# An attention and feed-forward block on eight cores: the last group's inverse roots move from GpSimd to ScalarE and VectorE

## The chip, the cores and the metric

One Trainium2 chip, all 8 cores, each with the same program on its own eighth of the batch. The metric is the device time in microseconds of the slowest core.

## What is computed

The reference, cut to what matters (b = 64 graphs, n = 128 nodes, d = 384, 8 heads, d_ff = 1536, fp32):

```python
q, k, v = (split_heads(x @ w + b) for w, b in ((wq, bq), (wk, bk), (wv, bv)))
attn = softmax(q @ k.T * dh**-0.5 + adj)
x1 = rmsnorm(x + (attn @ v) @ wo + bo, alpha1, gamma1)        # eps 1e-6
ff = silu(x1 @ w1 + b1) @ w2 + b2
x2 = rmsnorm(x1 + ff, alpha2, gamma2)                         # x*rsqrt(mean(x*x)+eps)*alpha+gamma
return layernorm(x + x2)                                      # (y-m)/sqrt(var+1e-5)
```

## The kernel before

Each core has 8 graphs. They are taken as 4 groups of 2 tiles; a tile is one graph, 128 tokens on the partitions. Every fp32 product is made of three fp32r products (high and low parts), so the weights and the activations are split into `_hi` and `_lo` tiles. The engines run side by side on different groups, and each engine has its order of steps written out by hand (`TENSOR_ORDER`, `SCALAR_ORDER`, `VECTOR_ORDER`, `GPSIMD_ORDER`, `SYNC_ORDER`; an entry `z.3:1` is step `z` of group 3, tile 1). An engine executes its list in order, and semaphores bind the steps of different engines, so a step whose input is late holds up all that stands behind it in its list.

The steps that matter here are those after the second feed-forward product (`down`), for group 3:

- `x1_b2` (GpSimd, L1076) adds `b2` to `x1`, and `add_gamma2` (GpSimd, L1082) adds `gamma2` to the copy of `x` for both tiles at once.
- `last.3:1` (VectorE, L977, L978, L980) copies the identity to `ident_r` and `x1_b2` of the last tile to `last_hi`, and forms `last_lo`. TensorE adds these two to the last tile's `down` sum with two extra matmuls (L692), ahead of its last two pairs of blocks, so that the last tile's residual is already in PSUM.
- `y2` (VectorE): for tile 0 the residual sum (L998) and the product with `alpha2` (L1001); for the last tile only the product with `alpha2` (L987), ahead of which a small instruction adds eps to the mean square (L984).
- `squares2` (ScalarE, L800, for the last tile L795) squares and sums; the sum arrives by a separate accumulator read.
- `rstd2` (GpSimd, L1098) raises the mean square to the power -0.5.
- `z` (VectorE): L1009 scales and adds the residual, L1013 and L1015 give mean and variance, L1017 adds eps.
- `rstd3` (GpSimd, L1105) raises that to the power -0.5, `out` (VectorE, L1021) normalizes, SyncE stores the tile (L478) and waits for the stores at the end (L499).

L785 and L789 are the feed-forward's ScalarE steps, L737 the softmax's exponential, L807 the first weight copies, L855 a constant's memset, L909 the softmax's reciprocal of 4 sums, L509 a helper that issues nearly all matmuls, L133 the end of the block.

Of the kernel before, what the change touches and what calls it, by code (L numbers as in the profile page):

```python
# [5 lines left out]
P = 128  # L6
F32 = mybir.dt.float32
F32R = mybir.dt.float32r
ALU = mybir.AluOpType
ACT = mybir.ActivationFunctionType  # L10
# [5 lines left out]
TILES = 2  # L16
RMS_EPS = 1e-6
LN_EPS = 1e-5
# [37 lines left out]
    silu.0:7-8 exp.2:6-7 squares1.1:0-1 silu.0:9-10 ctxT_hi.2:0 silu.0:11 exp.3:0 x1T_hi.1:0-1 exp.3:1-3 silu.1:0-1  # L56
    squares2.0:0 silu.1:2-3 squares2.0:1 ctxT_hi.2:1 silu.1:4-11 squares1.2:0 ctxT_hi.3:0 exp.3:4-7 squares1.2:1
    x1T_hi.2:0 squares2.1:0 x1T_hi.2:1 squares2.1:1 silu.2:0-2 ctxT_hi.3:1 silu.2:3-9 squares1.3:0 silu.2:10-11
    squares1.3:1 squares2.2:0 x1T_hi.3:0-1 squares2.2:1 silu.3:0-11 squares2.3:0-1
"""  # L60
VECTOR_ORDER = """
    xT_split.1:0 v.0:0 add_adj.0:0 max.0:0 add_adj.0:1 max.0:1 xT_split.2:0 norm.0:0-1 v.0:1 w_lo.0:2 add_adj.0:2
# [15 lines left out]
    residual1.3:1 hidden.2:11 hidden_hi.2:10-11 hidden_lo.2:10 out.1:1 x1_scaled.3:0 y2.2:0 x1_scaled.3:1 x1.3:0-1  # L78
    z.2:0 x1T_lo.3:0-1 y2.2:1 hidden.3:0 hidden_hi.3:0 z.2:1 hidden.3:1-2 hidden_hi.3:1-2 hidden.3:3-4 hidden_hi.3:3-4
    hidden.3:5 hidden_hi.3:5 hidden.3:6 hidden_hi.3:6 hidden.3:7-8 hidden_hi.3:7-8 hidden_lo.3:8 hidden.3:9  # L80
    hidden_hi.3:9 hidden.3:10 hidden_lo.3:9 hidden.3:11 hidden_hi.3:10-11 hidden_lo.3:10 out.2:0-1 last.3:1 y2.3:0
    z.3:0 y2.3:1 z.3:1 out.3:0-1
"""
GPSIMD_ORDER = """
    w_lo.0:1 w_lo.0:0 add_bo.0:0 w_lo.0:7 rstd1.0:0-1 x1_b2.0:0-1 add_gamma2.0:0 add_bo.1:0 hidden_lo.0:0-7
    hidden_lo.0:11 rstd1.1:0-1 hidden_lo.1:0-1 rstd2.0:0 hidden_lo.1:2 rstd2.0:1 hidden_lo.1:3 x1_b2.1:0-1 rstd3.0:0-1
    hidden_lo.1:4-7 add_bo.2:0 hidden_lo.1:11 rstd1.2:0-1 add_gamma2.1:0 rstd2.1:0 x1_b2.2:0 rstd2.1:1 x1_b2.2:1
    rstd3.1:0-1 hidden_lo.2:0-2 add_bo.3:0 hidden_lo.2:3-7 hidden_lo.2:11 rstd1.3:0-1 add_gamma2.2:0 rstd2.2:0
    x1_b2.3:0 rstd3.2:0 rstd2.2:1 hidden_lo.3:0-7 rstd3.2:1 hidden_lo.3:11 x1_b2.3:1 rstd2.3:0 add_gamma2.3:0
    rstd3.3:0 rstd2.3:1 rstd3.3:1  # L90
"""


# [11 lines left out]
def build(nc, xT_d, x_d, adj_d, watt_d, w1_d, w2_d, cols_d, rows_d, ident_d, out_d):  # L105
    G = x_d.shape[0]
# [10 lines left out]
    QK = 2 * KD  # L117
# [15 lines left out]
    with ExitStack() as ctx:  # L133

        def sb(name, shape, dt=F32):
            return ctx.enter_context(nc.sbuf_tensor(name, shape, dt))

        def signal(name, n=1):
            return Signal(ctx.enter_context(nc.semaphore(name)), n)
# [9 lines left out]
        ident = sb("ident", [P, P])  # L149
# [9 lines left out]
        x1_b2 = sb("x1_b2", [P, TILES, D])  # L159
        y2 = sb("y2", [P, TILES, D + 1])  # L160
# [17 lines left out]
        x1T_hi = sb("x1T_hi", [P, KD, NT], F32R)  # L178
        x1T_lo = sb("x1T_lo", [P, KD, NT], F32R)
        minus_half = sb("minus_half", [P, 1])  # L180

        mean_square = sb("mean_square", [P, 2, TILES])
        rstd = sb("rstd", [P, 2, TILES])
        moments = sb("moments", [P, TILES, 2])
        rstd3 = sb("rstd3", [P, TILES, 2])
# [34 lines left out]
        qk_done = signal("qk_done", QK)  # L220
        v_done = signal("v_done", TILES)
# [19 lines left out]
        squares2_done = signal("squares2_done", TILES)  # L241
# [24 lines left out]
        moments_done = signal("moments_done", TILES)  # L266
        eps3_added = signal("eps3_added", TILES)
        last_residual_hi_done = signal("last_residual_hi_done")
        last_residual_split = signal("last_residual_split")
        last_eps_added = signal("last_eps_added")  # L270
        out_ready = signal("out_ready", TILES)


# [3 lines left out]
        x1_b2_done = signal("x1_b2_done", TILES)  # L277
        rstd1_done = signal("rstd1_done", TILES)
        rstd2_done = signal("rstd2_done", TILES)
        rstd3_done = signal("rstd3_done", TILES)  # L280

        def row(name):
            return rows[:, ROW_NAMES.index(name), :]
# [4 lines left out]
        def plain(ap):  # L288

            return ap.bitcast(F32)  # L290
# [5 lines left out]
        LAST = (G - 1, TILES - 1)  # L296
        flat_hi, flat_lo = (a[:, :, :].rearrange("p k n -> p (k n)") for a in (xT_hi, xT_lo))
        last_hi, last_lo, ident_r = flat_hi[:, 0:D], flat_lo[:, 0:D], flat_hi[:, D : D + P]
# [81 lines left out]
        def bank(*tile):  # L380
            return psum[:, bank_of[tile], :]
# [327 lines left out]
        def _(act):  # L709
# [67 lines left out]
            def silu_parts(g, f):  # L777
# [10 lines left out]
                act.wait_ge(half_z_done.sem, half_z_done.at(g, f + 1))  # L788
                nc.scalar.activation(hT[:, f % RING, :], half_z[:, f % RING, :], ACT.Tanh).then_inc(tanh_done.sem, 1)  # L789

            def squares2(g, t):
                if (g, t) == LAST:
                    act.wait_ge(down_done.sem, down_done.at(g, t + 1))
                    act.wait_ge(out_stored[t].sem, out_stored[t].at(g - 1, 16))
                    nc.scalar.activation(  # L795
                        y2[:, t, 0:D], bank("down", g, t)[:, 0:D], ACT.Square, scale=D**-0.5, accum_out=mean_square[:, 1, t : t + 1]
                    ).then_inc(squares2_done.sem, 1)
                    return
                act.wait_ge(y2_done.sem, y2_done.at(g, t + 1))
                nc.scalar.activation(  # L800
                    bank("down", g, t)[:, 0 : D + 1], y2[:, t, :], ACT.Square, scale=D**-0.5, accum_out=mean_square[:, 1, t : t + 1]
                ).then_inc(squares2_done.sem, 1)

            for half in range(2):
                act.wait_ge(first_qk_in[half].sem, 16)
# [7 lines left out]
            def split_next_hi(_, n):  # L813
                split_hi(*LATE_PIECES[n])

            steps = {
                "w_hi": split_next_hi, "qk": evacuate_qk, "exp": exponentials, "probsT": evacuate_probsT,
                "ctxT_hi": context_hi, "squares1": squares1, "x1T_hi": x1T_high, "silu": silu_parts, "squares2": squares2,
            }
            for name, g, n, _ in in_order(SCALAR_ORDER):  # L820
                steps[name](g, n)
# [2 lines left out]
        def _(dve):  # L824
# [28 lines left out]

            def prepare_constants():
                nc.vector.memset(minus_half[:, :], -0.5)  # L855
                nc.vector.memset(x1[:, :, D:], (D * RMS_EPS) ** 0.5)
                dve.wait_ge(cols_in.sem, 16)
                nc.vector.tensor_scalar(cols_scaled[:, 0:KD], cols[:, 0:KD], SCALE, None, ALU.mult)
                nc.vector.tensor_scalar(cols_scaled[:, KD:], cols[:, col_at["b1"] : col_at["b1"] + KF], 0.5, None, ALU.mult).then_inc(consts_ready.sem, 1)
# [111 lines left out]
                ).then_inc(hT_lo_by_dve.sem, 1)  # L971

            def split_last_residual(g, t):
                dve.wait_ge(x1_b2_done.sem, x1_b2_done.at(g, t + 1))
                dve.wait_ge(qk_done.sem, qk_done.at(g, QK))
                dve.wait_ge(v_done.sem, v_done.at(g, TILES))
                nc.vector.tensor_copy(ident_r, ident[:, :])  # L977
                nc.vector.tensor_copy(last_hi, x1_b2[:, t, :]).then_inc(last_residual_hi_done.sem, 1)  # L978
                dve.wait_ge(last_residual_hi_done.sem, 1)
                nc.vector.tensor_tensor(last_lo, x1_b2[:, t, :], plain(last_hi), ALU.subtract).then_inc(last_residual_split.sem, 1)  # L980

            def last_residual2(g, t):
                dve.wait_ge(squares2_done.sem, squares2_done.at(g, t + 1))
                nc.vector.tensor_scalar(  # L984
                    mean_square[:, 1, t : t + 1], mean_square[:, 1, t : t + 1], RMS_EPS, None, ALU.add
                ).then_inc(last_eps_added.sem, 1)
                nc.vector.tensor_tensor(x1_b2[:, t, :], bank("down", g, t)[:, 0:D], row("alpha2"), ALU.mult).then_inc(y2_scaled.sem, 1)  # L987

            def residual2(g, t):
# [12 lines left out]

            def residual3(g, t):

                dve.wait_ge(rstd2_done.sem, rstd2_done.at(g, t + 1))
                dve.wait_ge(y2_scaled.sem, y2_scaled.at(g, t + 1))
                if t == 0:
                    dve.wait_ge(x_gamma2_done.sem, x_gamma2_done.at(g, 1))
                nc.vector.scalar_tensor_tensor(  # L1009
                    y2[:, t, 0:D], x1_b2[:, t, :], rstd[:, 1, t : t + 1], x_gamma2[:, t, :], ALU.mult, ALU.add  # L1010
                ).then_inc(z_done.sem, 1)
                dve.wait_ge(z_done.sem, z_done.at(g, t + 1))
                nc.vector.bn_stats(bn[:, :], y2[:, t, 0:D]).then_inc(bn_done.sem, 1)  # L1013
                dve.wait_ge(bn_done.sem, bn_done.at(g, t + 1))
                nc.vector.bn_aggr(moments[:, t, :], bn[:, :]).then_inc(moments_done.sem, 1)  # L1015
                dve.wait_ge(moments_done.sem, moments_done.at(g, t + 1))
                nc.vector.tensor_scalar(rstd3[:, t, 0:1], moments[:, t, 1:2], LN_EPS, None, ALU.add).then_inc(eps3_added.sem, 1)  # L1017

            def layernorm(g, t):
                dve.wait_ge(rstd3_done.sem, rstd3_done.at(g, t + 1))  # L1020
                nc.vector.tensor_scalar(  # L1021
                    y2[:, t, 0:D], y2[:, t, 0:D], moments[:, t, 0:1], rstd3[:, t, 1:2], ALU.subtract, ALU.mult
                ).then_inc(out_ready.sem, 1)
# [26 lines left out]
        def _(pool):  # L1050
# [40 lines left out]

            def inverse_rms(g, t, norm, squares_done, rstd_done):

                if (g, t, norm) == (*LAST, 1):
                    pool.wait_ge(last_eps_added.sem, 1)
                else:
                    pool.wait_ge(squares_done.sem, squares_done.at(g, t + 1))
                nc.gpsimd.tensor_tensor(  # L1098
                    rstd[:, norm, t : t + 1], mean_square[:, norm, t : t + 1], minus_half[:, :], ALU.pow
                ).then_inc(rstd_done.sem, 1)  # L1100
# [11 lines left out]
            def inverse_rms1(g, t):  # L1112
                inverse_rms(g, t, 0, squares1_done, rstd1_done)
# [74 lines left out]
```

## Time and profile before

| | |
|---|---|
| median of 3 runs | 196.3 us (195.49 to 198.47) |
| the profiled execution, its own time | 194.35 us |
| span of its slowest core (core 5) | 192.6 us |
| spans of its cores | 190.6 to 192.6 us |
| mean granted TensorE clock by core | 0.988 to 0.996 |

The span runs from the first to the last instruction of a core. The profiled execution's own time is 1.75 us longer than its longest span: that part lies outside the span. All rows in this document are of core 5 unless said otherwise.

### The profile page before, as it was taken

The numbers are of one execution on the slowest core, as the hardware profiler recorded it, in microseconds if no ns is written. First come the engines' busy times: TensorE is split into PE (matmuls) and PEld (weight loads), VectorE is DVE, ScalarE is ACT, GpSimd is POOL, SyncE is SP. The second block draws the span as 40 slices with busy tenths as digits, with TensorE's granted clock in tenths as the row PEclk, the third lists the DMA queues.
The fourth block names the chain that finished last, engine by engine and source line by source line (L and its number), as shares of the span: only waits on it lengthen the run. The fifth ranks groups of instructions, "written<-read, shape, count | busy, mean of one in ns | idle before, by whom it ended". The sixth has DMA issues, their size and how long they took to land.

```text
span 192.6 us, 3904 instructions; the slowest of 8 cores (190.6 to 192.6 us)
## 1 busy us (share of the span) xinstructions
PE 182.2 (95%) x1418; PEld 176.7 (92%) x1418; DVE 153.0 (79%) x324; ACT 107.8 (56%) x315; POOL 73.4 (38%) x84
## 2 busy tenths in 40 slices
PE   7698999999999999999999999999999999999950
PEld 7698899998999999989999999999999999999950
DVE  1285589899999887997889999889597785688653
ACT  3254589883993965980776557336547225664110
POOL 2000202030715464503009962144873752474431
PEclk9999999999999999999999999999999999999996
DMA  5967896999340423015003410334204100200202
GB/s 106 238 184 223 168 303 219 284 203 334 121 139 24 123 56 77 2 26 134 0 2 72 104 42 3 63 121 109 85 6 124 56 4 0 82 3 0 82 0 82
DMA packets 12147, 19.27 MB, mean 100 GB/s; under 512 B 1504, under 2 KB 9952, under 8 KB 12128
## 3 DMA queue, kind: packets, MB, share of 16 engines
q1 hardware_dynamic: 12128, 19.02, 35.6%
q8 instruction: 11, 0.18, 0.4%
q14 instruction: 8, 0.07, 0.1%
HBM read 13.77 MB, written 1.57 MB: 80 GB/s over the span
## 4 chain that ended last, share of the span: by engine, by line
PE 88%; DMA 5%; ACT 1%; issue 1%; SPq 1%; DVE 0%; POOLq 0%; POOL 0%; ACTq 0%
PE psum L509 74%; PE psum L632 4%; PE psum L606 4%; DMA xT<-xT_in 4%; PE psum L558 2%; PE psum L616 2%; DMA qkT_last<-qkT 2%; PE psum L655 1%; ACT qkT L731 1%; POOLq L133 0%; SPq L425 0%; POOL rstd L1098 0%; ACT y L795 0%; DVE y L1021 0%; SPq L487 0%
## 5 line engine op out<-in xcount | busy, mean ns | idle before, releaser
L509 PE MATMUL psum<-x1T_hi,w_hi 128*128 128x256 f32 x162 | 45.5, 281 | 0.0
L509 PE MATMUL psum<-x1T_hi,w_lo 128*128 128x256 f32 x162 | 45.2, 279 | 0.0
L509 PE MATMUL psum<-x1T_lo,w_hi 128*128 128x256 f32 x162 | 45.2, 279 | 0.0
L1088 POOL TENSOR_TENSOR hT_lo<-hT,hT_hi 128x256 fp32r<-128x256 f32 x36 | 28.9, 815 | 41.3 <-DVE hT_hi L965 41.3
L509 PE MATMUL psum<-w_hi,hT_hi 128*128 128x384 f32 x96 | 32.9, 342 | 0.0
L785 ACT ACTIVATE half_z<-psum,cols_scaled 128x256 f32<-128x256 f32 x48 | 22.7, 472 | 17.8 <-POOL hT_lo L1088 10.5
L509 PE MATMUL psum<-w_hi,hT_lo 128*128 128x384 f32 x96 | 32.3, 336 | 0.0
L509 PE MATMUL psum<-w_lo,hT_hi 128*128 128x384 f32 x96 | 32.2, 336 | 0.0
L737 ACT ACTIVATE probs<-probs,neg_max 128x128 f32<-128x128 f32 x64 | 25.0, 395 | 10.9 <-DVE neg_max L895 10.8
L509 PEld LDWEIGHTS psum<-x1T_hi,w_hi 128*128 128x128 f32 x162 | 30.4, 188 | 0.3 <-issue 0.2
L957 DVE SCALAR_TENSOR_TENSOR hT<-hT,half_z 128x256 f32<-128x256 f32 x48 | 23.7, 509 | 8.9 <-ACT hT L789 8.6
L509 PEld LDWEIGHTS psum<-x1T_hi,w_lo 128*128 128x128 f32 x162 | 30.5, 188 | 0.0
L509 PEld LDWEIGHTS psum<-x1T_lo,w_hi 128*128 128x128 f32 x162 | 30.3, 187 | 0.0
L789 ACT ACTIVATE hT<-half_z 128x256 f32<-128x256 f32 x48 | 20.2, 420 | 1.5
L1054 POOL TENSOR_TENSOR w_lo<-stage,w_hi 128x384 fp32r<-128x384 f32 (+1 forms) x3 | 5.5, 1839 | 34.3 <-ACT w_hi L713 19.0
L509 PEld LDWEIGHTS psum<-w_hi,hT_hi 128*128 128x128 f32 x96 | 18.0, 188 | 0.4 <-issue 0.2
L509 PEld LDWEIGHTS psum<-w_lo,hT_hi 128*128 128x128 f32 x96 | 18.1, 188 | 0.0
L509 PEld LDWEIGHTS psum<-w_hi,hT_lo 128*128 128x128 f32 x96 | 18.0, 188 | 0.0
L965 DVE CAST hT_hi<-hT 128x256 fp32r<-128x256 f32 x48 | 15.6, 354 | 0.3
L850 DVE TENSOR_TENSOR w_lo<-stage,w_hi 128x1536 fp32r<-128x1536 f32 (+2 forms) x12 | 13.7, 1155 | 2.3 <-ACT w_hi L807 2.3
L1098 POOL TENSOR_TENSOR rstd<-mean_square,minus_half 128x1 f32<-128x1 f32 x16 | 9.9, 624 | 13.6 <-ACT psum L763 7.2
L713 ACT CAST w_hi<-stage 128x384 fp32r<-128x384 f32 (+2 forms) x12 | 11.4, 969 | 5.0 <-DMA stage<-watt_in 3.7
(105 smaller groups left out, 388.2 us busy)
## 6 DMA issues: line engine op xcount, KB each, us to landing
stage<-w_in SPq DMA_DIRECT2D x6, 768.0 KB, 8.7
probsT<-probs SPq DMA_DIRECT2D x16, 128.0 KB, 2.8
stage<-watt_in SPq DMA_DIRECT2D x8, 192.0 KB, 6.3
x<-x_in SPq DMA_DIRECT2D x4, 384.0 KB, 4.1
x_gamma<-x_in SPq DMA_DIRECT2D x4, 384.0 KB, 3.5
out<-y SPq DMA_DIRECT2D x8, 192.0 KB, 1.9
xT<-xT_in SPq DMA_DIRECT2D x3, 384.0 KB, 5.2
rows<-rows_in SPq DMA_DIRECT2D x1, 960.0 KB, 12.2
```

The lines of the kernel that those rows point to most:

```text
L509: done = nc.tensor.matmul(out, left[a](step), right[b](step), start=first and n == 0 and m == 0, stop=last and n == len(steps) - 1 and m == 2,
L606: done = nc.tensor.matmul(bank("scores", g, t, odd)[:, tokens(c)], q, k, start=True, stop=True)
L632: done = nc.tensor.matmul(bank("context", g, t)[64 * odd : 64 * (odd + 1), tokens(c)], v[:, t, h, :], probsT[:, :, odd * HALF + c, :], sta ...
L713: nc.scalar.copy(w_hi[:, unit, at], stage[:, unit % STAGES, at]).then_inc(hi_done[name, k].sem, 1)
L737: done = nc.scalar.activation(probs_of(g, slice(j, j + 1)), probs_of(g, slice(j, j + 1)), ACT.Exp, bias=neg_max[:, j : j + 1], accum_out=e ...
L785: nc.scalar.activation(half_z[:, f % RING, :], bank("up", g, f)[:, 0:NT], ACT.Identity, bias=cols_scaled[:, KD + f : KD + f + 1], scale=0. ...
L789: nc.scalar.activation(hT[:, f % RING, :], half_z[:, f % RING, :], ACT.Tanh).then_inc(tanh_done.sem, 1)
L850: nc.vector.tensor_tensor(w_lo[:, unit, at], stage[:, unit % STAGES, at], plain(w_hi[:, unit, at]), ALU.subtract).then_inc(lo_done[name, k ...
L957: nc.vector.scalar_tensor_tensor(hT[:, f % RING, :], hT[:, f % RING, :], 1.0, half_z[:, f % RING, :], ALU.add, ALU.mult).then_inc(hT_done. ...
L965: nc.vector.tensor_copy(hT_hi[:, f, :], hT[:, f % RING, :]).then_inc(hT_hi_done.sem, 1)
L1088: nc.gpsimd.tensor_tensor(hT_lo[:, f, :], hT[:, f % RING, :], plain(hT_hi[:, f, :]), ALU.subtract).then_inc(hT_lo_by_pool.sem, 1)
L1098: nc.gpsimd.tensor_tensor(rstd[:, norm, t : t + 1], mean_square[:, norm, t : t + 1], minus_half[:, :], ALU.pow).then_inc(rstd_done.sem, 1)
```

## The change

For group 3 alone, both inverse roots of both tiles are taken as ScalarE's square root, with eps as its bias, and VectorE's reciprocal; the other groups keep GpSimd's power. A ScalarE root on a dummy operand stands after the last feed-forward step, ahead of the first square of group 3 (step `table`). The copies to `ident_r` and `last_hi` go to ScalarE (step `last_hi`). VectorE's last steps are reordered: `y2.3:0` now stands ahead of `last.3:1`, and `out.3:0` ahead of `y2.3:1`. GpSimd's list ends with `add_gamma2.3:0`, with no power ahead of it. Two small memsets of the two eps values are added to `prepare_constants`.

```diff
 SCALAR_ORDER
-    squares1.3:1 squares2.2:0 x1T_hi.3:0-1 squares2.2:1 silu.3:0-11 squares2.3:0-1
+    squares1.3:1 squares2.2:0 x1T_hi.3:0-1 squares2.2:1 silu.3:0-11 last_hi.3:1 table.3:0
+    squares2.3:0 root3.3:0 squares2.3:1 root3.3:1
 VECTOR_ORDER
-    ... out.2:0-1 last.3:1 y2.3:0 z.3:0 y2.3:1 z.3:1 out.3:0-1
+    ... out.2:0-1 y2.3:0 last.3:1 z.3:0 out.3:0 y2.3:1 z.3:1 out.3:1
 GPSIMD_ORDER
-    ... x1_b2.3:1 rstd2.3:0 add_gamma2.3:0 rstd3.3:0 rstd2.3:1 rstd3.3:1
+    ... x1_b2.3:1 add_gamma2.3:0
+            def last_residual_hi(g, t):
+                act.wait_ge(qk_done.sem, qk_done.at(g, QK))
+                act.wait_ge(v_done.sem, v_done.at(g, TILES))
+                nc.scalar.copy(ident_r, ident[:, :])
+                act.wait_ge(x1_b2_done.sem, x1_b2_done.at(g, t + 1))
+                nc.scalar.copy(last_hi, x1_b2[:, t, :]).then_inc(last_residual_hi_done.sem, 1)
+            def load_root_table(_, t):
+                nc.scalar.activation(root[:, 0, t : t + 1], last_eps[:, 0:1], ACT.Sqrt)
+            def last_root2(t):
+                act.wait_ge(squares2_done.sem, squares2_done.at(G - 1, t + 1))
+                nc.scalar.activation(
+                    root[:, 0, t : t + 1], mean_square[:, 1, t : t + 1], ACT.Sqrt,
+                    bias=last_eps[:, 0:1] if t == TILES - 1 else 0.0,
+                ).then_inc(last_root2_done.sem, 1)
+            def last_root3(_, t):
+                act.wait_ge(moments_done.sem, moments_done.at(G - 1, t + 1))
+                nc.scalar.activation(
+                    root[:, 1, t : t + 1], moments[:, t, 1:2], ACT.Sqrt, bias=last_eps[:, 1:2]
+                ).then_inc(last_root3_done.sem, 1)
 squares2: calls last_root2(t) behind it for group 3
 prepare_constants:
+                nc.vector.memset(last_eps[:, 0:1], RMS_EPS)
+                nc.vector.memset(last_eps[:, 1:2], LN_EPS)
 split_last_residual: the two copies and their waits are gone, the subtraction stays
 last_residual2:
-                nc.vector.tensor_scalar(
-                    mean_square[:, 1, t : t + 1], mean_square[:, 1, t : t + 1], RMS_EPS, None, ALU.add
-                ).then_inc(last_eps_added.sem, 1)
 residual3:
-                dve.wait_ge(rstd2_done.sem, rstd2_done.at(g, t + 1))
+                if g == G - 1:
+                    dve.wait_ge(last_root2_done.sem, t + 1)
+                    nc.vector.reciprocal(rstd[:, 1, t : t + 1], root[:, 0, t : t + 1]).then_inc(last_rstd2_done.sem, 1)
+                    dve.wait_ge(last_rstd2_done.sem, t + 1)
...
+                if g == G - 1:
+                    return
                 dve.wait_ge(moments_done.sem, moments_done.at(g, t + 1))
                 nc.vector.tensor_scalar(rstd3[:, t, 0:1], moments[:, t, 1:2], LN_EPS, None, ALU.add).then_inc(eps3_added.sem, 1)
 layernorm:
-                dve.wait_ge(rstd3_done.sem, rstd3_done.at(g, t + 1))
+                if g == G - 1:
+                    dve.wait_ge(last_root3_done.sem, t + 1)
+                    nc.vector.reciprocal(rstd3[:, t, 1:2], root[:, 1, t : t + 1]).then_inc(last_rstd3_done.sem, 1)
+                    dve.wait_ge(last_rstd3_done.sem, t + 1)
```

## Rows read from the trace of the kernel before

**Rows 1.** The page: its first line and part 1, busy time by engine.

```profile
span 192.6 us, 3904 instructions; the slowest of 8 cores (190.6 to 192.6 us)
PE 182.2 (95%) x1418; PEld 176.7 (92%) x1418; DVE 153.0 (79%) x324; ACT 107.8 (56%) x315; POOL 73.4 (38%) x84
```

**Rows 2.** Timeline of TensorE's end (start us, us, engine, line, operation).

```profile
183.19 0.35 PE L692 MATMUL psum<-xT_hi 128*128 128x384 f32 x1
...
185.46 0.34 PE L509 MATMUL psum<-w_hi,hT_lo 128*128 128x384 f32 x1
```

**Rows 3.** The chain that ended last, from 186 us on.

```profile
187.23 1.70 issue
188.93 0.76 POOLq L133
```

**Rows 4.** Timeline of ScalarE from 175 us on (idle before, its releaser in brackets).

```profile
175.04 0.48 ACT L785 ACTIVATE half_z<-psum,cols_scaled 128x256 f32<-128x256 f32 x1
175.55 0.42 ACT L789 ACTIVATE hT<-half_z 128x256 f32<-128x256 f32 x1
180.61 0.50 ACT L800 ACTIVATE psum<-y 128x385 f32<-128x385 f32 x1 [4.64 <-DVE y L998]
...
185.83 0.49 ACT L795 ACTIVATE y<-psum 128x384 f32<-128x384 f32 x1 [4.60 <-PE psum L509]
186.22 0.20 ACT L795 ACTIVATION_READ_ACCUMULATOR y<-psum 128x1 f32 x1
```

**Rows 5.** Timeline of VectorE in the tail.

```profile
183.82 0.62 DVE L1009 SCALAR_TENSOR_TENSOR y<-x_b,rstd,x_gamma 128x384 f32<-128x384 f32 x1 [2.64 <-POOL x_gamma L1082]
...
186.45 0.15 DVE L984 TENSOR_SCALAR mean_square<-mean_square 128x1 f32<-128x1 f32 x1 [1.00 <-ACT y L795]
186.52 0.55 DVE L987 TENSOR_TENSOR x_b<-psum,rows 128x384 f32<-128x384 f32 x1
187.26 0.62 DVE L1009 SCALAR_TENSOR_TENSOR y<-x_b,rstd,x_gamma 128x384 f32<-128x384 f32 x1 [0.20 <-POOL rstd L1098]
...
188.51 0.18 DVE L1015 BATCH_NORM_AGGREGATE moments<-bn 128x2 f32<-128x6 f32 x1
188.73 0.15 DVE L1017 TENSOR_SCALAR rstd<-moments 128x1 f32<-128x1 f32 x1
...
189.71 0.48 DVE L1021 TENSOR_SCALAR y<-y,moments,rstd 128x384 f32<-128x384 f32 x1 [0.44 <-POOL rstd L1105]
```

**Rows 6.** Timeline of GpSimd from 177 us on.

```profile
177.73 1.12 POOL L1076 TENSOR_TENSOR x_b<-x,rows 128x384 f32<-128x384 f32 x1
...
181.83 1.85 POOL L1082 TENSOR_TENSOR x_gamma<-x_gamma,rows 128x768 f32<-128x768 f32 x1
...
186.68 0.55 POOL L1098 TENSOR_TENSOR rstd<-mean_square,minus_half 128x1 f32<-128x1 f32 x1 [0.61 <-DVE mean_square L984]
188.96 0.71 POOL L1105 TENSOR_TENSOR rstd<-rstd,minus_half 128x1 f32<-128x1 f32 x1 [1.74 <-DVE rstd L1017]
```

**Rows 7.** The stores: SyncE's timeline, and the page's DMA issues.

```profile
189.30 1.26 SPq L478 DMA_DIRECT2D out<-y  x2
...
out<-y SPq DMA_DIRECT2D x8, 192.0 KB, 1.9
```

**Rows 8.** Groups of ScalarE instructions (busy us, mean ns of one).

```profile
L737 ACT ACTIVATE probs<-probs,neg_max 128x128 f32<-128x128 f32 x64 | 25.0, 395 | 10.9 <-DVE neg_max L895 10.8
...
L807 ACT ACT_TABLE_LOAD x1 | 1.3, 1283 | 0.7 <-PEq L1181 0.7
L807 ACT CAST w_hi<-stage 128x384 fp32r<-128x384 f32 x2 | 1.0, 513 | 3.8 <-DMA stage<-watt_in 3.8
```

**Rows 9.** Groups of VectorE instructions by form: the reciprocal.

```profile
L909 DVE RECIPROCAL inv_sum<-exp_sum 128x4 f32<-128x4 f32 x16 | 2.8, 172 | 0.2
```

**Rows 10.** Timeline of VectorE at 180 us: the first tile's residual sum.

```profile
180.02 0.56 DVE L998 TENSOR_TENSOR y<-psum,x_b 128x384 f32<-128x384 f32 x1
```

**Rows 11.** Timeline of VectorE near the start: a memset in `prepare_constants`.

```profile
13.31 0.06 DVE L855 MEMSET minus_half<- 128x1 f32 x1
```

More of the change, by code:

```diff
@@ L80 @@
     hidden.3:5 hidden_hi.3:5 hidden.3:6 hidden_hi.3:6 hidden.3:7-8 hidden_hi.3:7-8 hidden_lo.3:8 hidden.3:9
-    hidden_hi.3:9 hidden.3:10 hidden_lo.3:9 hidden.3:11 hidden_hi.3:10-11 hidden_lo.3:10 out.2:0-1 last.3:1 y2.3:0
-    z.3:0 y2.3:1 z.3:1 out.3:0-1
+    hidden_hi.3:9 hidden.3:10 hidden_lo.3:9 hidden.3:11 hidden_hi.3:10-11 hidden_lo.3:10 out.2:0-1 y2.3:0 last.3:1
+    z.3:0 out.3:0 y2.3:1 z.3:1 out.3:1
 """
@@ L88 @@
     rstd3.1:0-1 hidden_lo.2:0-2 add_bo.3:0 hidden_lo.2:3-7 hidden_lo.2:11 rstd1.3:0-1 add_gamma2.2:0 rstd2.2:0
-    x1_b2.3:0 rstd3.2:0 rstd2.2:1 hidden_lo.3:0-7 rstd3.2:1 hidden_lo.3:11 x1_b2.3:1 rstd2.3:0 add_gamma2.3:0
-    rstd3.3:0 rstd2.3:1 rstd3.3:1
+    x1_b2.3:0 rstd3.2:0 rstd2.2:1 hidden_lo.3:0-7 rstd3.2:1 hidden_lo.3:11 x1_b2.3:1 add_gamma2.3:0
 """
@@ L180, in build @@
         minus_half = sb("minus_half", [P, 1])
+        last_eps = sb("last_eps", [P, 2])
+        root = sb("root", [P, 2, TILES])
         mean_square = sb("mean_square", [P, 2, TILES])
@@ L269, in build @@
         last_residual_split = signal("last_residual_split")
-        last_eps_added = signal("last_eps_added")
+        last_root2_done = signal("last_root2_done", TILES)
+        last_root3_done = signal("last_root3_done", TILES)
+        last_rstd2_done = signal("last_rstd2_done", TILES)
+        last_rstd3_done = signal("last_rstd3_done", TILES)
         out_ready = signal("out_ready", TILES)
@@ L797, in squares2 @@
                     ).then_inc(squares2_done.sem, 1)
-                    return
+                    return last_root2(t)
                 act.wait_ge(y2_done.sem, y2_done.at(g, t + 1))
@@ L802, in squares2 @@
                 ).then_inc(squares2_done.sem, 1)
+                if g == G - 1:
+                    last_root2(t)
             for half in range(2):
@@ L817, in _ @@
                 "w_hi": split_next_hi, "qk": evacuate_qk, "exp": exponentials, "probsT": evacuate_probsT,
-                "ctxT_hi": context_hi, "squares1": squares1, "x1T_hi": x1T_high, "silu": silu_parts, "squares2": squares2,
+                "ctxT_hi": context_hi, "squares1": squares1, "x1T_hi": x1T_high, "silu": silu_parts, "squares2": squares2, "root3": last_root3,
+                "last_hi": last_residual_hi, "table": load_root_table,
             }
@@ L973, in split_last_residual @@
             def split_last_residual(g, t):
[L974 to L978, printed above, removed]
                 dve.wait_ge(last_residual_hi_done.sem, 1)
@@ L1003, in residual3 @@
             def residual3(g, t):
-                dve.wait_ge(rstd2_done.sem, rstd2_done.at(g, t + 1))
+                if g == G - 1:
+                    dve.wait_ge(last_root2_done.sem, t + 1)
+                    nc.vector.reciprocal(rstd[:, 1, t : t + 1], root[:, 0, t : t + 1]).then_inc(last_rstd2_done.sem, 1)
+                    dve.wait_ge(last_rstd2_done.sem, t + 1)
+                else:
+                    dve.wait_ge(rstd2_done.sem, rstd2_done.at(g, t + 1))
                 dve.wait_ge(y2_scaled.sem, y2_scaled.at(g, t + 1))
@@ L1019, in layernorm @@
             def layernorm(g, t):
-                dve.wait_ge(rstd3_done.sem, rstd3_done.at(g, t + 1))
+                if g == G - 1:
+                    dve.wait_ge(last_root3_done.sem, t + 1)
+                    nc.vector.reciprocal(rstd3[:, t, 1:2], root[:, 1, t : t + 1]).then_inc(last_rstd3_done.sem, 1)
+                    dve.wait_ge(last_rstd3_done.sem, t + 1)
+                else:
+                    dve.wait_ge(rstd3_done.sem, rstd3_done.at(g, t + 1))
                 nc.vector.tensor_scalar(
@@ L1092, in inverse_rms @@
             def inverse_rms(g, t, norm, squares_done, rstd_done):
[L1094 to L1097, printed above, removed]
+                pool.wait_ge(squares_done.sem, squares_done.at(g, t + 1))
                 nc.gpsimd.tensor_tensor(
```

## The prediction

> **What bounds the kernel now.** I read the page first, for where an edit of a few small instructions could count at all. TensorE is busy 182.2 of 192.6 us, VectorE 153.0 and GpSimd 73.4 [rows 1]: over nearly the whole span matmuls set the pace, and an edit of the other engines is hidden unless it holds TensorE up. Then TensorE's own end: its last matmul starts at 185.46 and lasts 0.34, so it is done at 185.80 [rows 2]. What follows, 6.8 us to the end of the span, is a serial tail in which TensorE has nothing to do. The change touches only group 3's last steps, so the tail is where it can pay, and the stretch from about 176 to 185.8 us is where it can do harm.
>
> The chain of waits names the two stages of the tail badly: it calls 1.70 us from 187.23 "issue" and 0.76 us from 188.93 "POOLq" [rows 3]. Read against the engines' timelines these are VectorE's normalization steps and GpSimd's second power. The tail of the slowest core in order:
>
> - ScalarE squares 185.83 and reads its sum until 186.42 [rows 4].
> - VectorE adds eps at 186.45, GpSimd takes the power 186.68 to 187.23 [rows 5, 6]. Meanwhile VectorE multiplies by `alpha2`, 186.52 to 187.07 [rows 5].
> - VectorE starts `z` at 187.26 and has mean and variance at 188.51 + 0.18 = 188.69, adds eps at 188.73 (0.15), GpSimd takes the power 188.96 to 189.67, VectorE normalizes 189.71 to 190.19 [rows 5, 6].
> - SyncE issues the last store; a store lands 1.9 us after its issue [rows 7], and the span ends at 192.6.
>
> **The change, part by part.**
>
> *The first root in the tail.* Between the read sum (186.42) and `z` (187.26) there are 0.84 us now. A ScalarE root of 128x1 stands nowhere in this trace. From below its nearest row is the accumulator read, 0.20 [rows 4]; from above the exponential of 128x128 with a bias column, 0.395 [rows 8]. Two ScalarE operations of 384 and of 256 elements take 0.513 and 0.42 [rows 8, 4], 0.73 ns an element, and 0.395 less 128 x 0.73 ns is 0.30: I take 0.30, an estimate. A ScalarE step that waits for ScalarE's own signal starts 0.03 after it (175.04 + 0.48 to 175.55 [rows 4]), and VectorE starts 0.03 after ScalarE (186.42 to 186.45). So the root is ready at 186.42 + 0.03 + 0.30 = 186.75. VectorE isn't: with the eps addition gone it starts the `alpha2` product at 186.45 rather than 186.52, and is in it until 187.00. The reciprocal takes 0.17 (128x4 [rows 9]) and may start about 0.07 ahead of the end of the one before, as the product does now behind the eps addition (186.45 + 0.15 against 186.52); it ends at 187.10, and behind its own signal, 0.04, `z` starts at 187.14. **Gain 0.12**, and not more: the `alpha2` product is what ends last here, and the root could take up to about 0.45 with no effect.
>
> *The second root.* From mean and variance (188.69) to the normalization (189.71) there are 1.02 us now: an addition, a power of 0.71 and three changes of hand. After: 0.03 to ScalarE, 0.30 root with eps as bias, 0.03 to VectorE, 0.17 reciprocal, 0.04 for its signal: 0.57. Nothing else runs beside it. **Gain 0.45**; with the root at 0.20 it is 0.55, at 0.395 it is 0.36. From the other side, if ScalarE after 2 us of idleness took as long as GpSimd's power (0.71) the gain would be 0.04.
>
> *The stores.* Now `out.3:0` ends just ahead of the last tile's, and the two stores are issued within 1.26 us [rows 7]. After, the first goes out some 4.5 us before the last. A store takes 1.9 us to land in the median of eight, most of which stood alone, so being alone buys nothing: 0.
>
> *The copies and the table on ScalarE.* ScalarE is idle from 175.97 to 180.61 [rows 4]. The identity copy (128x128, at most 0.395) fits at once. `last_hi` must wait for `x1_b2`, done at 177.73 + 1.12 = 178.85 [rows 6]; it runs 178.88 to 179.39 at 0.51. The trace has one table load, 1.283 us [rows 8], and no instruction between it and the next ones that shows a further cost. So the table is in at 180.67 and the dummy root done at 180.97. The first tile's square, which started at 180.61, then starts at 180.97: it is held up 0.36 us. Behind that: the square and its read 0.59, as the last tile's (185.83 to 186.42), root 0.03 + 0.30, reciprocal and hops 0.24, `z` at 182.13. From there to mean and variance it is 1.43 (187.26 to 188.69), so 183.56; the root at 183.89, the normalization 184.13 to 184.61. Cover: ScalarE's critical square of the last tile, now queued behind `root3.3:0`, is due at 185.83, 1.94 us after; VectorE's `y2.3:1`, now queued behind `out.3:0`, is due at 186.45, 1.84 us after. **Cost 0** under that cover, and all that exceeds it would count in full.
>
> What a switch of table costs is the one figure on which a rule speaks against the change. The Trainium skill, page "ScalarE: Activation LUTs", section "What ACT_TABLE_LOAD costs", gives a load of about 1283 ns, which the row here has to the nanosecond, and adds about 1380 ns of drain, 2.66 us in all for every switch to another set. By the page the chain above would be 1.38 us later and the cover 0.46 us rather than 1.84; the sum would be the same.
>
> *`gamma2` and GpSimd.* The addition of `gamma2` (1.85) stood behind a power and started at 181.83; it held the first tile's `z` back until 183.82 [rows 6, 5]. It can now start at 178.85 and is done at 180.70, ahead of `z` at 182.13: the stall goes, and the square's chain is late next. That is what makes room for `out.3:0` ahead of `y2.3:1`. It isn't on the path, so worth 0 by itself.
>
> *The low part of the last residual.* TensorE waits for `last_lo` at 183.19 [rows 2]. VectorE does it now behind `y2.3:0`, whose first operation started at 180.02 [rows 10] and can't start later than that now; two operations of 0.56 and 0.60 and the subtraction of 0.56 end by about 181.8. Cover 1.4 us, cost 0.
>
> *Two memsets at the start*, 0.06 each [rows 11], between operations that run into one another: 0.02, at most 0.12 if they delay the splits of the weights.
>
> **The sum:** 0.12 + 0.45 - 0.02 = 0.55 us. The span goes from 192.6 to 192.05 and the profiled execution from 194.35 to 193.8. The median shown, 196.3, is 1.95 above that execution; a constant gain carries over, so I expect 195.7. Bounds from the unknown terms: a gain of 0.0 (a slow root, late memsets) to 0.7.
>
> **Rivals.**
>
> 1. *The root on ScalarE is no quicker than the power.* Against: every ScalarE row of 128x256 or less is under 0.5 us. For: no row of 128x1 with a bias column, straight after idleness. Then only the dropped eps addition and the hops are gained, 0 to 0.25: 196.2.
>
> 2. *A table is switched in the tail.* One load serves copy, identity, exponential, tanh and square in this trace; whether square lies beside root in the set that is loaded, no row tells. If not, the last tile's root needs a load behind its square: 186.42 to 187.70, the root until 188.03, reciprocal and hops 0.24, `z` at 188.27, 1.01 later than now; the 0.45 of the second root remains, with 0.02 for the memsets, so 0.6 slower: 196.9. If the load for the square, too, is only made when TensorE has finished, 1.28 more: 198.2. It decides from the first switch that lies behind 185.80, and it is the mechanism on the other side. By the page's 2.66 us a switch the two would be 198.3 and 200.9.
>
> 3. *The first tile's chain holds up the last tile's.* It is now ahead of it in ScalarE's and VectorE's lists. It decides from 1.84 us of delay, for instance if `last_hi` on ScalarE or the table waited for something that I don't see. Each us beyond is a us of time: with a delay of 3 us, 0.6 slower, 196.9.
>
> **How the numbers follow.** Forecast 0.78 (195.7), rival 1 0.12 (196.2), rival 2 0.06 (196.9 to 198.2), rival 3 0.04 (196.9). The likely terms span only 195.6 to 196.9; the executions shown, from 194.35 to 198.47, spread more than that, so the range is mostly the spread of a median: 194.2 to 197.2, which takes in rivals 1 and 3 and the mild form of 2. Two per cent is 3.9 us, about what a measurement of this kernel can tell from no change, and nearly all cases lie within it: faster 0.01, same 0.97, slower 0.02 (the dear form of rival 2 with the spread of a measurement on top).
>
> **What would show it.** Right: one more table load between 179 and 181 us and none behind; `last_lo` well ahead of the two residual matmuls with no idle time of TensorE before them; ScalarE's roots near 0.3 us; `z` of the last tile 0.7 us after the read sum, with VectorE released by itself rather than by ScalarE; 0.57 us from mean and variance to the normalization; a tail of 6.2 us behind TensorE's last matmul rather than 6.8. Wrong: a table load behind 185.8, a root above 0.5 us, a wait of ScalarE's last square for anything but TensorE, or a TensorE that ends later than 185.8 relative to its start for a reason that the change brings.

## The result, and the profile after

The changed kernel takes 195.13 us (median of 19 runs), the kernel before, run beside it, 196.27 us (19 runs). The ratio is 0.9961, with a 95% interval of 0.9942 to 0.998: 0.8 us less, 0.4 to 1.1. The forecast was 0.55 us less and 195.7. Executions in a slower state of the chip (one of the changed kernel here, of 197.83 us) are left out of the ratios and the mean spans.

A gain of this size is hard to see in spans, since the ends of TensorE's work differ by 2.0 us before and 2.4 us after from core to core within one execution. The tail, from the end of TensorE's last matmul to the end of the span, is far steadier: before, it is 6.72 to 6.95 us over the eight cores, 6.80 in the median; after, 6.10 to 6.22, 6.17 in the median. All tails below are such medians of one profiled execution. The slowest core (core 7) ended later than before, at 193.0 us rather than 192.6, since its TensorE ended at 186.82 rather than 185.80:

```profile
184.22 0.35 PE L698 MATMUL psum<-xT_hi 128*128 128x384 f32 x1
...
186.48 0.34 PE L515 MATMUL psum<-w_hi,hT_lo 128*128 128x384 f32 x1
```

That the change isn't what moved this end is seen in the mean of the eight cores' spans, over all executions: when the changed kernel was timed again, this mean was 0.54 us less than that of the kernel before (standard error 0.08; 11 and 22 executions), nearly the whole gain of the tail. What lies ahead of the tail changed by some 0.1 us, hardly more than the error.

VectorE in the tail of the changed kernel (start us, us, engine, line, operation):

```profile
187.47 0.56 DVE L1017 TENSOR_TENSOR x_b<-psum,rows 128x384 f32<-128x384 f32 x1 [2.08 <-ACT y L828]
187.94 0.15 DVE L1037 RECIPROCAL rstd<-root 128x1 f32<-128x1 f32 x1
188.14 0.62 DVE L1044 SCALAR_TENSOR_TENSOR y<-x_b,rstd,x_gamma 128x384 f32<-128x384 f32 x1
...
189.39 0.18 DVE L1050 BATCH_NORM_AGGREGATE moments<-bn 128x2 f32<-128x6 f32 x1
189.93 0.16 DVE L1059 RECIPROCAL rstd<-root 128x1 f32<-128x1 f32 x1 [0.36 <-ACT root L820]
190.13 0.48 DVE L1063 TENSOR_SCALAR y<-y,moments,rstd 128x384 f32<-128x384 f32 x1
```

They answer to [rows 5]. The read sum is there at 187.43 (the last row but two of the next fence, 187.24 + 0.19), `z` starts at 188.14: 0.71 us against 0.84. The reciprocal has no idle time in brackets: it was not waiting for the root, but for VectorE's own product L1017, in which the root was hidden. From the aggregate's end, 189.57, to the normalization, 190.13, it is 0.56 us against 1.02; here the reciprocal does wait for the root (0.36).

ScalarE in the same stretch and ahead of it, as [rows 4]:

```profile
179.90 0.51 ACT L803 CAST xT_hi<-x_b 128x384 fp32r<-128x384 f32 x1 [2.72 <-POOL x_b L1118]
180.44 1.28 ACT L807 ACT_TABLE_LOAD   x1
181.73 0.20 ACT L807 ACTIVATE root<-last_eps 128x1 f32<-128x1 f32 x1
181.84 0.48 ACT L833 ACTIVATE psum<-y 128x385 f32<-128x385 f32 x1
...
184.37 0.29 ACT L820 ACTIVATE root<-moments,last_eps 128x1 f32<-128x1 f32 x1 [1.70 <-DVE moments L1050]
186.85 0.49 ACT L828 ACTIVATE y<-psum 128x384 f32<-128x384 f32 x1 [2.19 <-PE psum L515]
187.24 0.19 ACT L828 ACTIVATION_READ_ACCUMULATOR y<-psum 128x1 f32 x1
187.47 0.29 ACT L812 ACTIVATE root<-mean_square,last_eps 128x1 f32<-128x1 f32 x1
189.60 0.29 ACT L820 ACTIVATE root<-moments,last_eps 128x1 f32<-128x1 f32 x1 [1.84 <-DVE moments L1050]
```

One table load at 180.44 and none behind it, though a square stands between two roots: both are served by one load. The root takes 0.29 with a bias column and 0.20 with none. The last square waits for TensorE alone.

The first tile, on VectorE:

```profile
181.04 0.56 DVE L1028 TENSOR_TENSOR y<-psum,x_b 128x384 f32<-128x384 f32 x1 [0.95 <-DMA out<-y]
...
182.13 0.55 DVE L1013 TENSOR_TENSOR xT_lo<-x_b,xT_hi 128x384 fp32r<-128x384 f32 x1
...
184.90 0.48 DVE L1063 TENSOR_SCALAR y<-y,moments,rstd 128x384 f32<-128x384 f32 x1
```

`last_lo` is done at 182.68. TensorE's residual matmul, the first row of its fence above, starts at 184.22, 1.54 us later, and doesn't wait. `y2.3:0` starts 5.78 us ahead of TensorE's end, as before (180.02 against 185.80), though the copies no longer stand ahead of it: now it waits for the store of tile 0 of group 2 (the 0.95 in brackets), whose buffer it writes over. Before, the copies and the subtraction of `last.3:1` filled that gap to its end.

### The profile page after: what moved, and what is told of

It reads as the page before. It is cut to its first block, busy times and chain, and to the rows that moved or that the text cites. A ratio compares the mean times of both kernels' runs of the same rounds, so it can differ in the third digit from the quotient of the medians.

```text
span 193.0 us, 3909 instructions; the slowest of 8 cores (190.6 to 193.0 us)
## 1 busy us (share of the span) xinstructions
PE 182.6 (95%) x1418; PEld 176.8 (92%) x1418; DVE 152.4 (79%) x325; ACT 110.5 (57%) x323; POOL 71.4 (37%) x80
## 4 chain that ended last, share of the span: by engine, by line
PE 81%; DMA 10%; SPq 3%; ACT 3%; DVE 2%; issue 1%
PE psum L515 69%; DMA stage<-w_in 4%; DMA xT<-xT_in 4%; PE psum L638 4%; PE psum L612 3%; DMA qkT_last<-qkT 2%; PE psum L564 2%; PE psum L661 1%; PE psum L622 1%; SPq L431 1%; ACT qkT L737 1%; ACT w_hi L719 1%; DVE y L1044 0%; ACT y L828 0%; DVE bn L1048 0%
## 5 line engine op out<-in xcount | busy, mean ns | idle before, releaser
L995 DVE SCALAR_TENSOR_TENSOR hT<-hT,half_z 128x256 f32<-128x256 f32 x48 | 24.4, 525 | 9.9 <-ACT hT L795 9.7
L1003 DVE CAST hT_hi<-hT 128x256 fp32r<-128x256 f32 x48 | 13.9, 318 | 0.3
L515 PE MATMUL psum<-w_hi,ctxT 128*128 128x384 f32 x48 | 13.9, 343 | 0.0
```

Of the source, the lines that this page charges most:

```text
L515: done = nc.tensor.matmul(out, left[a](step), right[b](step), start=first and n == 0 and m == 0, stop=last and n == len(steps) - 1 and m == 2,
L995: nc.vector.scalar_tensor_tensor(hT[:, f % RING, :], hT[:, f % RING, :], 1.0, half_z[:, f % RING, :], ALU.add, ALU.mult).then_inc(hT_done. ...
L1003: nc.vector.tensor_copy(hT_hi[:, f, :], hT[:, f % RING, :]).then_inc(hT_hi_done.sem, 1)
```

## The experiments

All are judged by the tail, since one profiled execution fixes it to about 0.1 us while the timed ratios carry intervals of some 0.5%.

**The order without the roots.** The kernel before, with the new orders and the copies on ScalarE, but with GpSimd's power everywhere:

```diff
-    ... silu.3:0-11 squares2.3:0-1
+    ... silu.3:0-11 last_hi.3:1 squares2.3:0-1
-    ... out.2:0-1 last.3:1 y2.3:0 z.3:0 y2.3:1 z.3:1 out.3:0-1
+    ... out.2:0-1 y2.3:0 last.3:1 z.3:0 out.3:0 y2.3:1 z.3:1 out.3:1
-    ... x1_b2.3:1 rstd2.3:0 add_gamma2.3:0 ...
+    ... x1_b2.3:1 add_gamma2.3:0 rstd2.3:0 ...
```

> The kernel before with all that the change reorders (the two copies on ScalarE, gamma2 without a power ahead of it, out of tile 0 ahead of y2 of tile 1), but with GpSimd's power for every root and no root or second table on ScalarE. The measure is the tail, from the end of TensorE's last matmul to the end of the span: 6.8 us before, 6.2 in the changed kernel. Theory (the gain is the two roots alone): tail 6.8, ratio to before 1.000. Rival (the reordering gives part of it, the store of tile 0 out of the way of the last one): tail 6.5 or less, the two stores no longer beside each other, and landing sooner.

Tail 6.61, ratio 0.9978 (0.9957 to 0.9999). The reordering alone saves 0.19 us: the theory had nothing, the rival 0.3 or more by the stores, and neither was right. The row that differs from [rows 6] is the last tile's second power, 0.55 rather than 0.71:

```profile
190.16 0.55 POOL L1108 TENSOR_TENSOR rstd<-rstd,minus_half 128x1 f32<-128x1 f32 x1 [1.74 <-DVE rstd L1020]
```

**The order, with one step put back.** Only `out.3:0` goes back:

```diff
 orders_only
-    z.3:0 out.3:0 y2.3:1 z.3:1 out.3:1
+    z.3:0 y2.3:1 z.3:1 out.3:0-1
```

> The kernel orders_only with one edit: out.3:0 back behind z.3:1 in VectorE's list, so that VectorE normalizes tile 0 while GpSimd takes the last tile's second power. orders_only had a tail of 6.61 us against 6.80 of the kernel before, with powers of 0.55 us rather than 0.71. Theory (VectorE's normalization slows GpSimd's power beside it): the last power is 0.71 again, 1.02 us from the aggregate to the normalization rather than 0.86, tail 6.8. Rival (the 0.19 us come from the two stores being apart, or from the copies on ScalarE): the power stays at 0.55; with the stores beside each other again the time from the last normalization to the end grows, or nothing changes and the tail stays 6.6.

Tail 6.78, ratio 0.9994 (0.9962 to 1.0026). VectorE and GpSimd of this kernel, at the last power:

```profile
190.40 0.47 DVE L1024 TENSOR_SCALAR y<-y,moments,rstd 128x384 f32<-128x384 f32 x1
191.31 0.48 DVE L1024 TENSOR_SCALAR y<-y,moments,rstd 128x384 f32<-128x384 f32 x1 [0.44 <-POOL rstd L1108]
```

```profile
190.56 0.71 POOL L1108 TENSOR_TENSOR rstd<-rstd,minus_half 128x1 f32<-128x1 f32 x1 [1.74 <-DVE rstd L1020]
```

With the normalization of tile 0 (190.40 to 190.87) lying across its start, the power takes 0.71 again; 0.17 of the tail comes back with it. The other parts of the reordering (the copies on ScalarE, `gamma2` earlier) are worth the 0.02 that is left between 6.78 and 6.80, which is nothing at this precision. That this overlap is what the order removes is shown: one step moved, one row longer by 0.16. It isn't the store of tile 0, which moved with it: the DMA engines carry nothing until 191.6, and the power is done at 191.27.

The trace of the kernel before had this overlap, and others, in rows that the prediction doesn't use:

```profile
101.98 0.96 DVE L957 SCALAR_TENSOR_TENSOR hT<-hT,half_z 128x256 f32<-128x256 f32 x2
...
188.80 0.47 DVE L1021 TENSOR_SCALAR y<-y,moments,rstd 128x384 f32<-128x384 f32 x1
```

```profile
102.10 0.73 POOL L1098 TENSOR_TENSOR rstd<-mean_square,minus_half 128x1 f32<-128x1 f32 x1
```

The normalization at 188.80 lies across the start of the power of 0.71 at 188.96 [rows 6], and a power beside the feed-forward's product at L957, both of whose inputs are in SBUF, takes 0.73. But the power at 186.68 takes 0.55 though VectorE's product L987 runs beside it for 0.39 us [rows 5, 6]; that one reads one of its inputs from PSUM. So it is not any work of VectorE that slows the power. By which path it does so no run here tells. The Trainium skill, "GPSIMD Engine Reference", section "Key points", says that GpSimd shares its SBUF interfaces with VectorE and contends with those of its instructions that run in a 2-port mode or have two SBUF inputs. The 0.73 beside L957 and the 0.55 beside L987 agree with the second; whether the normalization, with one tile as its input, runs in such a mode no run here shows.

**One root at a time.** The first root of both tiles of group 3 back to GpSimd:

```diff
 the changed kernel
-    x1_b2.3:1 add_gamma2.3:0
+    x1_b2.3:1 add_gamma2.3:0 rstd2.3:0-1
 squares2: no last_root2; last_residual2: the eps addition again
 residual3: waits for rstd2_done, no reciprocal
```

> The changed kernel with the first root (RMS) of group 3 by GpSimd's power and the eps addition on VectorE again; the second root stays on ScalarE and VectorE. Theory: the first root was worth 0.13 us, since the product with alpha2 ends last there; tail 6.3 (6.2 + 0.13), 0.84 us from the read sum to z against 0.71. Rival (each root is worth its own shortening, power and addition against root and reciprocal, about 0.3): tail 6.5.

Tail 6.31, ratio 0.9969 (0.9937 to 1.0): the first root is worth 0.14, as the theory has it (the rival had 0.3). From the read sum to `z` it is 0.85 us again in the median of the cores, against 0.71.

The second root back to GpSimd:

```diff
 the changed kernel
-    squares2.3:0 root3.3:0 squares2.3:1 root3.3:1
+    squares2.3:0-1
-    x1_b2.3:1 add_gamma2.3:0
+    x1_b2.3:1 add_gamma2.3:0 rstd3.3:0-1
 residual3: the eps addition again; layernorm: waits for rstd3_done, no reciprocal
```

> The changed kernel with the second root (LayerNorm) of group 3 by GpSimd's power behind an eps addition on VectorE; the first root stays on ScalarE and VectorE. Theory: the second root was worth 0.46 us; tail 6.65 (6.2 + 0.46), 1.02 us from the aggregate to the normalization against 0.56. Rival (evenly shared): tail 6.5.

Tail 6.44, ratio 0.9973 (0.9941 to 1.0004). The second root is worth 0.27 (6.44 against 6.17) to 0.30 (6.61 against 6.31), not 0.46: the theory was wrong here, and the rival's tail of 6.5 was nearer, though its even shares (0.14 and 0.27) weren't right either. With `out.3:0` gone from its side the power takes 0.55 and the stage 0.85 (188.54 to 189.39), as VectorE's and GpSimd's rows of this kernel show.

```profile
188.36 0.18 DVE L1050 BATCH_NORM_AGGREGATE moments<-bn 128x2 f32<-128x6 f32 x1
188.57 0.15 DVE L1052 TENSOR_SCALAR rstd<-moments 128x1 f32<-128x1 f32 x1
189.39 0.48 DVE L1061 TENSOR_SCALAR y<-y,moments,rstd 128x384 f32<-128x384 f32 x1 [0.66 <-POOL rstd L1142]
```

```profile
188.81 0.55 POOL L1142 TENSOR_TENSOR rstd<-rstd,minus_half 128x1 f32<-128x1 f32 x1 [4.68 <-DVE rstd L1052]
```

Taken one after another, the steps from 6.80 to 6.17 are 0.19 for the order, 0.30 for the second root (6.61 to 6.31) and 0.14 for the first (6.31 to 6.17). They make up 0.63 of necessity; what the other kernel adds is that the second root is worth nearly the same (0.27) beside the first one.

**The table load in the tail.** No early root, and tile 0 by power, so that the last tile's root is ScalarE's first:

```diff
 the changed kernel
-    ... last_hi.3:1 table.3:0
-    squares2.3:0 root3.3:0 squares2.3:1 root3.3:1
+    ... last_hi.3:1
+    squares2.3:0 squares2.3:1 root3.3:1
-    x1_b2.3:1 add_gamma2.3:0
+    x1_b2.3:1 add_gamma2.3:0 rstd2.3:0 rstd3.3:0
```

> The changed kernel without the early root: tile 0 of group 3 uses GpSimd's power, so the first root on ScalarE is that of the last tile, behind its square. Theory (a switch costs the 1.28 us of its row): from the read sum to z it takes 0.03 + 1.28 + 0.03 + 0.29 + 0.24 = 1.84 rather than 0.71, so the tail is 7.3 us and the kernel 0.5 us slower than before. Rival (a switch costs 2.66 us, the load and a drain beside it, which is what the Trainium skill states): 3.2 from the read sum to z, tail 8.7, 1.9 us slower than before. Third: the load is made ahead of the wait for the square and costs nothing, tail 6.2.

Tail 7.30, ratio 1.0003 (0.9976 to 1.003). The tail is 0.5 longer than before, as the theory of 1.28 us has it; the timed ratio doesn't tell 0.5 us from none, but the mean span over all cores and executions is 0.50 us longer too (standard error 0.08). ScalarE:

```profile
186.47 0.19 ACT L828 ACTIVATION_READ_ACCUMULATOR y<-psum 128x1 f32 x1
186.69 1.28 ACT L812 ACT_TABLE_LOAD   x1
187.98 0.29 ACT L812 ACTIVATE root<-mean_square,last_eps 128x1 f32<-128x1 f32 x1
```

The load starts 0.03 behind the accumulator read and the root 0.01 behind the load: 1.32 us from the read sum to the root, against 0.04 in the changed kernel, so a switch costs 1.28 us here. The tail grows by 1.13 and not by 1.28, since the root was hidden behind VectorE's product for part of its time.

**How much cover the first tile's chain has.** Two more switches ahead of its square:

```diff
 the changed kernel
-    ... last_hi.3:1 table.3:0
+    ... last_hi.3:1 table.3:0 away.3:0 again.3:0
+            def leave_root_table(_, t):
+                nc.scalar.activation(spare[:, 0:1], last_eps[:, 0:1], ACT.Exp)
+            def load_root_table_again(_, t):
+                nc.scalar.activation(spare[:, 1:2], last_eps[:, 0:1], ACT.Sqrt)
```

> The changed kernel with one exponential and one more root of 128x1 behind the early root, so two more table loads ahead of tile 0's square; nothing of the result changes. Theory (a switch costs 1.28 us and the cover of tile 0's chain is 2.1 us): the chain is 2.9 us later, 0.75 more than the cover, tail 6.9. Rival (a switch costs 2.66 us): 5.6 us later, tail 9.6. Third (tile 0's chain doesn't hold up the last tile's): tail 6.17.

Tail 6.96, 0.79 more than in the changed kernel, ratio to before 0.9977 (0.9944 to 1.0011). ScalarE:

```profile
181.66 1.28 ACT L808 ACT_TABLE_LOAD   x1
182.95 0.20 ACT L808 ACTIVATE root<-last_eps 128x1 f32<-128x1 f32 x1
183.16 1.28 ACT L811 ACT_TABLE_LOAD   x1
184.45 0.20 ACT L811 ACTIVATE spare<-last_eps 128x1 f32<-128x1 f32 x1
184.66 1.28 ACT L814 ACT_TABLE_LOAD   x1
185.96 0.20 ACT L814 ACTIVATE spare<-last_eps 128x1 f32<-128x1 f32 x1
186.06 0.48 ACT L840 ACTIVATE psum<-y 128x385 f32<-128x385 f32 x1
...
188.60 0.29 ACT L827 ACTIVATE root<-moments,last_eps 128x1 f32<-128x1 f32 x1 [1.70 <-DVE moments L1057]
188.80 0.47 ACT L835 ACTIVATE y<-psum 128x384 f32<-128x384 f32 x1
```

TensorE ended at 188.04 on this core, and the last square, due at 188.07, starts at 188.80, right behind tile 0's root. The square of tile 0 comes 1.98 us ahead of TensorE's end, against 4.98 in the changed kernel (181.84 to 186.82): the chain is 3.0 us later, 0.79 of which shows, so the cover is 2.2 us. The rival that the first tile can hold up the last one is real beyond that point. And 12 more roots instead of the switches, which the cover should absorb:

```diff
 the changed kernel
-    ... last_hi.3:1 table.3:0
+    ... last_hi.3:1 table.3:0 more.3:0
+            def more_roots(_, t):
+                for n in range(12):
+                    nc.scalar.activation(spare[:, n : n + 1], last_eps[:, 0:1], ACT.Sqrt)
```

> The changed kernel with 12 more roots of 128x1 behind the early root: some 1.3 us more of ScalarE ahead of tile 0's square. Theory (cover 2.1 us): tile 0's chain is 1.3 us later and the tail stays 6.17. Rival (the cover is below 1 us): the tail grows by what exceeds it, 0.3 us or more.

Tail 6.16, ratio 0.9974 (0.9936 to 1.0012). The 12 roots took 1.21 us, moved the square of tile 0 by 1.1 us and cost nothing.

**The order, with the roots in place.** In the changed kernel `out.3:0` goes behind `z.3:1`:

```diff
-    z.3:0 out.3:0 y2.3:1 z.3:1 out.3:1
+    z.3:0 y2.3:1 z.3:1 out.3:0-1
```

> The changed kernel with out.3:0 behind z.3:1. GpSimd has nothing to do there, but tile 0's reciprocal and normalization stand ahead of the last tile's reciprocal. Theory: 0.17 + 0.04 + 0.48 - 0.08 of VectorE, against the 0.32 us that the root takes: about 0.3 us longer from the aggregate to the last normalization (0.85 against 0.56), tail 6.45. Rival (it is hidden behind the root): tail 6.17.

Tail 6.31, ratio 0.9987 (0.9951 to 1.0022): 0.14 more, between theory (0.3) and rival (none). VectorE:

```profile
189.83 0.18 DVE L1050 BATCH_NORM_AGGREGATE moments<-bn 128x2 f32<-128x6 f32 x1
189.93 0.13 DVE L1059 RECIPROCAL rstd<-root 128x1 f32<-128x1 f32 x1
190.09 0.48 DVE L1063 TENSOR_SCALAR y<-y,moments,rstd 128x384 f32<-128x384 f32 x1
190.49 0.16 DVE L1059 RECIPROCAL rstd<-root 128x1 f32<-128x1 f32 x1
190.68 0.48 DVE L1063 TENSOR_SCALAR y<-y,moments,rstd 128x384 f32<-128x384 f32 x1
```

Tile 0's reciprocal starts 0.08 ahead of the aggregate's end, since it waits for nothing, so part of it is hidden: 0.67 us from the aggregate's end to the last normalization, not 0.85.

**The changed kernel again, and a try at a better one**, which normalizes and stores the last tile in two halves from two queues:

```diff
 the changed kernel, layernorm of the last tile
-                nc.vector.tensor_scalar(y2[:, t, 0:D], ...).then_inc(out_ready.sem, 1)
+                for half in (slice(0, D // 2), slice(D // 2, D)):
+                    nc.vector.tensor_scalar(y2[:, t, half], ...).then_inc(last_half_ready.sem, 1)
 SyncE stores the first half, ScalarE's queue the second
```

> The changed kernel as it is, timed beside the next one. Theory: tail 6.17 us again, 0.6 us less than before, ratio to before 0.997 (0.996 was measured).

> The changed kernel with the last tile normalized and stored in two halves of 192 columns: SyncE stores the first half while VectorE does the second, ScalarE's queue stores the second. A try for a version that beats both. Theory (a store's 1.9 us is mostly fixed, some 0.6 us is transfer): the second normalization ends about 0.2 us later than the one of 384 columns, its store of half the size lands 0.3 us sooner, tail 6.1. Rival (the time to landing doesn't depend on the size): tail 6.4.

The changed kernel: tail 6.14, ratio 0.9978 (0.9953 to 1.0002). The halves: tail 6.19, ratio 0.9964 (0.9947 to 0.9981). The two halves of the normalization take 0.67 us together against 0.48, and their stores land 1.6 and 1.7 us after their issue against 1.9: what the smaller store saves the second instruction uses up. The two intervals overlap nearly whole, so no version better than the changed kernel was found.

**The tails against the spans.** The mean span over all cores and executions, which doesn't rest on one profiled execution, can be set beside each tail (us, against the kernel before):

| kernel | tail | mean span (standard error) |
|---|---|---|
| `orders_only` | -0.19 | -0.15 (0.07) |
| `orders_out_late` | -0.02 | +0.08 (0.15) |
| `first_root_by_power` | -0.49 | -0.53 (0.08) |
| `second_root_by_power` | -0.36 | -0.41 (0.12) |
| `table_in_tail` | +0.50 | +0.50 (0.08) |
| `late_by_switches` | +0.16 | +0.12 (0.11) |
| `late_within_cover` | -0.64 | -0.23 (0.17) |
| `out_late` | -0.49 | -0.32 (0.13) |
| `changed_again` | -0.66 | -0.54 (0.08) |
| `store_in_halves` | -0.61 | -0.45 (0.08) |

Nine of the ten agree within two standard errors; `late_within_cover`, with eight executions, lies 2.4 away, and its trace doesn't say why.

## Why the prediction was right, and the step in it that missed

- *What bounds the kernel*: the tail moved, and what lies ahead of it by some 0.1 us, hardly more than the error. `last_lo` came 1.54 us ahead of its matmul (1.4 forecast), and the copies and the table on ScalarE held nothing up.
- *The first root*, 0.12 forecast: 0.13 by the rows, 0.14 by taking it away.
- *The second root*, 0.45 forecast: this is the step that missed, though its sum came out. The stage did shorten by 0.46 (1.02 to 0.56), but only 0.30 of that is the root. The other 0.16 is the order: the prediction took GpSimd's power at the 0.71 of its row without asking why it was longer than the 0.55 of the one before it [rows 6], and priced moving `out.3:0` at nothing. That step was worth 0.17 in the tail by itself. The forecast for the stage came out because the change moves the step as well as the root, so the shares were wrong and not the sum.
- *The roots' length*, 0.30 estimated: 0.294 with a bias column; 0.20 without one, where the estimate was 0.10 high.
- *The switch of table*: 1.28 us was taken, with 2.66 us by the Trainium skill, "ScalarE: Activation LUTs", section "What ACT_TABLE_LOAD costs", set beside it. The rows show 1.28 to 1.30 and no drain behind it, in the tail as in the back-to-back switches; by 2.66 the expectations had tails of 8.7 and 9.6, and they were 7.30 and 6.96. Here the measurement decides.
- *The cover of tile 0's chain*, 1.84 and 1.94 forecast: 2.09 on VectorE (`out.3:0` ends at 185.38, the last tile's product starts at 187.47) and 2.19 on ScalarE (184.66 to 186.85). A delay of 1.1 us cost nothing, one of 3.0 us cost 0.79.
- *The stores*, 0 forecast: the last store landed 1.9 us after its issue before, with the other one 0.9 us ahead of it, and after, with the other one over 5 us ahead.
- *The two memsets*, 0.02 forecast: from the memset of `minus_half` to the next step of the weights' splitting it is 0.15 us with them (13.27 to 13.42) and 0.14 without (13.31 to 13.45). They cost nothing that the tail could show.
- *Rivals*: the root was quicker than the power (1 falls); square and root are served by one load (2 falls, with its price of a 1.28 us load in the tail shown right); tile 0's chain stayed within its cover (3 falls, with its point of decision near 2.2 us and not 1.84).
- *The sum*: 0.55 forecast, 0.63 by the tails, 0.8 (0.4 to 1.1) by the timed ratio. The part of 0.8 above 0.63 is within the interval, and nothing in the traces asks for another cause. Timed again, the ratio gave 0.4 us less with an interval that reaches no change (0.9978, to 1.0002), and the mean span 0.54. The median of 195.13 falls into the stated range of 194.2 to 197.2, but so does that of the kernel before, 196.27: it is the tail that bears the forecast out, not the range.

## What to carry to other kernels

When a small instruction on the critical path shows two lengths in one trace, ask what lies beside the longer one before pricing its replacement: here a third of what looked like a slow engine was another engine's untimely work, and moving one step in a list got it back. The table load was free here, in an idle stretch longer than it, but every step that is put ahead of the last one in an engine's list spends cover; work out that cover, since beyond it each microsecond counts. Judge changes of a few tenths of a microsecond by a stretch between two events on the same core, or by the mean span over all cores of many executions, rather than by the span of the slowest core.

## What was not expected of the hardware

GpSimd's power of 128x1 takes 0.55 us alone, 0.55 us beside a VectorE product that reads PSUM, 0.71 us when VectorE's in-place normalization of 128x384 runs across its start, and 0.73 us beside a product of two SBUF tiles. A switch of ScalarE's table costs its 1.28 us and some 0.03 us of gaps, also three times in a row between the exponential's and the root's tables.
